# Products into an unread bank in the run-out and ahead of the first expert, counted out per gap of TensorE

### What does this kernel compute?

```python
x = x + xattn0(layernorm(x), ctx)            # 16 heads of 64
x = x + attn0(layernorm(x))                  # rotary, 16 heads of 16
x = x + bitlinear_ffn(layernorm(x))          # quantised, hidden width 1024
x = x + xattn1(ctx, ctx, layernorm(x), mask) # masked, 16 heads of 16
x = x + attn1(layernorm(x))                  # with a bias by distance
x = x + moe(layernorm(x))                    # 32 experts, 4 per token
```

### What does the change do?

Twenty-two entries `0:warm.N` are put into `TENSOR_FINISH`, between stages. Each makes TensorE do N products of a 128x128 bf16 identity with 128x512 bf16 weights, without a wait and without a signal, into a PSUM bank that holds nothing needed at that point. The counts are 7, 9, 5, 4, 16, 4, 7, 3, 3, 4, 4, 4, 12, 4, 10, 8, 16, 2, 4, 9, 13 and 45, 193 products in all; the last 45 stand ahead of the first expert. The other engines' lists are the same as before.

```diff
 TENSOR_FINISH
...
-    2:d_tr.7 2:d_av.3 1:f_ht 2:d_r 1:f_down 3:m_out 2:d_o 0:b_xt 0:b_qkv 1:d_xt 2:c_xt 1:d_g 2:c_qkv 1:d_s.0
-    0:b_qkt 0:b_s 1:d_tr.0 2:c_s 1:d_tr.1 1:d_av.0 0:b_tr 1:d_s.1 0:b_av 1:d_tr.2 0:b_aot 0:b_wo 1:d_tr.3 2:c_tr
...
-    0:d_tr.4 1:m_xt 1:m_gu 0:d_tr.5 0:d_av.2 0:d_tr.6 1:m_out 0:d_tr.7 0:d_av.3 0:d_r 0:d_o 0:c_xt 0:c_qkv 0:c_s
-    0:c_tr 0:c_av 0:c_aot 0:c_wo 0:m_xt 0:m_gu 0:m_out
+    2:d_tr.7 2:d_av.3 1:f_ht 2:d_r 1:f_down 3:m_out 2:d_o 0:warm.7 0:b_xt 0:b_qkv 0:warm.9 1:d_xt 2:c_xt 1:d_g
+    2:c_qkv 1:d_s.0 0:b_qkt 0:warm.5 0:b_s 1:d_tr.0 2:c_s 1:d_tr.1 1:d_av.0 0:b_tr 1:d_s.1 0:b_av 1:d_tr.2
+    0:b_aot 0:b_wo 1:d_tr.3 0:warm.4 2:c_tr 1:d_av.1 1:d_s.2 2:c_av 1:d_tr.4 2:c_aot 1:d_tr.5 2:c_wo 1:d_av.2
+    1:d_s.3 2:m_xt 2:m_gu 0:f_xt 0:f_up 0:warm.16 2:m_out 1:d_tr.6 1:d_tr.7 1:d_av.3 1:d_r 0:warm.4 1:d_o
+    0:warm.7 0:f_ht 0:warm.3 1:c_xt 0:f_down 1:c_qkv 0:warm.3 0:d_xt 0:d_g 1:c_s 0:d_s.0 0:d_s.1 0:warm.4
+    0:d_tr.0 0:d_tr.1 0:warm.4 1:c_tr 0:d_av.0 1:c_av 0:d_s.2 0:d_tr.2 1:c_aot 0:d_tr.3 1:c_wo 0:d_av.1 0:d_s.3
+    0:d_tr.4 1:m_xt 1:m_gu 0:d_tr.5 0:d_av.2 0:warm.4 0:d_tr.6 0:warm.12 1:m_out 0:d_tr.7 0:d_av.3 0:d_r
+    0:warm.4 0:d_o 0:warm.10 0:c_xt 0:c_qkv 0:warm.8 0:c_s 0:warm.16 0:c_tr 0:warm.2 0:c_av 0:warm.4 0:c_aot
+    0:c_wo 0:warm.9 0:m_xt 0:m_gu 0:warm.13 0:m_out 0:warm.45
...
+            masked_begun = []
+
             def d_xt(t):
+                if t.c == TILES - 1:
+                    masked_begun.append(t)
                 pe.wait_ge(masked.sem, masked.at(t, "xn"))
...
+            def warm(t, n):
+                bank = psW[:] if not masked_begun else psB[:, 0, :]
+                for _ in range(n):
+                    mm(bank, identb[:], up_w[:, 0, 0:512], True, True)
```

More of the change, by code:

```diff
@@ L160 @@
     0:a_tr.6 1:f_up 2:d_av.2 0:a_z.6 2:d_s.3 3:m_xt 0:a_tr.7 0:a_v.0 0:a_z.7 3:m_gu 0:a_v.1 0:a_y 2:d_tr.6
-    2:d_tr.7 2:d_av.3 1:f_ht 2:d_r 1:f_down 3:m_out 2:d_o 0:b_xt 0:b_qkv 1:d_xt 2:c_xt 1:d_g 2:c_qkv 1:d_s.0
-    0:b_qkt 0:b_s 1:d_tr.0 2:c_s 1:d_tr.1 1:d_av.0 0:b_tr 1:d_s.1 0:b_av 1:d_tr.2 0:b_aot 0:b_wo 1:d_tr.3 2:c_tr
-    1:d_av.1 1:d_s.2 2:c_av 1:d_tr.4 2:c_aot 1:d_tr.5 2:c_wo 1:d_av.2 1:d_s.3 2:m_xt 2:m_gu 0:f_xt 0:f_up
-    2:m_out 1:d_tr.6 1:d_tr.7 1:d_av.3 1:d_r 1:d_o 0:f_ht 1:c_xt 0:f_down 1:c_qkv 0:d_xt 0:d_g 1:c_s 0:d_s.0
-    0:d_s.1 0:d_tr.0 0:d_tr.1 1:c_tr 0:d_av.0 1:c_av 0:d_s.2 0:d_tr.2 1:c_aot 0:d_tr.3 1:c_wo 0:d_av.1 0:d_s.3
-    0:d_tr.4 1:m_xt 1:m_gu 0:d_tr.5 0:d_av.2 0:d_tr.6 1:m_out 0:d_tr.7 0:d_av.3 0:d_r 0:d_o 0:c_xt 0:c_qkv 0:c_s
-    0:c_tr 0:c_av 0:c_aot 0:c_wo 0:m_xt 0:m_gu 0:m_out
+    2:d_tr.7 2:d_av.3 1:f_ht 2:d_r 1:f_down 3:m_out 2:d_o 0:warm.7 0:b_xt 0:b_qkv 0:warm.9 1:d_xt 2:c_xt 1:d_g
[7 more added lines that the diff above has]
+    0:c_wo 0:warm.9 0:m_xt 0:m_gu 0:warm.13 0:m_out 0:warm.45
 """)
@@ L215 @@
 """)
-STAGE_NAMES = {name for order in (TENSOR_ORDER, SCALAR_ORDER, VECTOR_ORDER, GPSIMD_ORDER) for _, name, _ in order}
+STAGE_NAMES = {name for order in (TENSOR_ORDER, SCALAR_ORDER, VECTOR_ORDER, GPSIMD_ORDER) for _, name, _ in order} | {"warm"}
 def build(nc, a):
```

### Where does the old version spend its time?

One profiled execution on the slowest core, in us unless ns is written; L12 is line 12 of the kernel. 1 busy time (PEld: TensorE's weight loads), 2 busy tenths in 40 slices (PEclk: granted clock), 3 DMA queues, 4 the chain that ended last, 5 costly groups with the idle time before them and its releaser, 6 DMA issues.

```text
span 3011.9 us, 59797 instructions
## 1 busy us (share of the span) xinstructions
PE 2823.8 (94%) x23400; PEld 2305.4 (77%) x23432; DVE 1973.5 (66%) x5687; ACT 1819.5 (60%) x4740; POOL 564.7 (19%) x620
## 2 busy tenths in 40 slices
PE   5899999999999999999999999999999999976583
PEld 4778888888888888888888888888888888854462
DVE  3345766767666667676766666776767666665584
ACT  3466666666667666666666766666666667643141
POOL 0001111111111111111110111111111111122273
PEclk9999999999999999999999999999999999986696
DMA  7301211111100111111111011111111100000398
GB/s 246 97 20 66 70 44 43 41 38 39 34 28 17 39 38 38 37 38 38 37 33 36 6 36 37 37 37 37 37 36 36 33 23 19 21 21 26 70 184 232
DMA packets 150057, 153.95 MB, mean 51 GB/s; under 512 B 34169, under 2 KB 143927, under 8 KB 148976
## 3 DMA queue, kind: packets, MB, share of 16 engines
q1 hardware_dynamic: 133264, 133.37, 14.2%
q0 software_dynamic: 15360, 12.57, 2.7%
q10 hardware_dynamic: 1152, 4.19, 0.3%
HBM read 129.14 MB, written 49.91 MB: 59 GB/s over the span
## 4 chain that ended last, share of the span: by engine, by line
PE 88%; DMA 3%; DVE 3%; SPq 2%; POOL 2%; issue 1%; ACT 1%; POOLq 0%; DVEq 0%
PE psS L677 24%; PE psW L677 19%; PE psC L677 12%; PE psB L677 9%; PE psD L677 9%; PE psW L760 4%; PE psD L937 4%; PE psC L821 1%; PE psB L821 1%; PE psB L694 1%; PE psC L694 1%; SPq L576 1%; DMA out_odd<-wv,wkT 1%; DMA cxT<-out_odd 1%; POOL out_odd L1347 1%
## 5 line engine op out<-in xcount | busy, mean ns | idle before, releaser
L677 PE MATMUL psS<-cxT,qk 128*128 128x256 f32 x2048 | 492.5, 383 | 1.8 <-ACT prA L1081 1.8
L677 PE MATMUL psW<-prTA,cx 128*128 128x256 f32 x2048 | 491.0, 383 | 0.7 <-ACT prTA L1053 0.7
L677 PEld LDWEIGHTS psW<-prTA,cx 128*128 128x128 f32 x2048 | 377.1, 190 | 62.7 <-issue 16.6
L677 PEld LDWEIGHTS psS<-cxT,qk 128*128 128x128 f32 x2048 | 369.7, 190 | 47.8 <-ACT prA L1081 2.2
L1434 DVE TENSOR_REDUCE smA<-psS 128x2 f32<-128x512 f32 x256 | 177.1, 692 | 317.0 <-PE psS L677 314.2
L1281 POOL TENSOR_TENSOR stB<-stB,neg_half 128x1 f32<-128x1 f32 x128 | 70.7, 552 | 1599.6 <-DVE stB L1404 1299.4
L1081 ACT ACTIVATE prA<-psS,smA 128x256 f32<-128x256 f32 x512 | 238.0, 470 | 193.8 <-DVE smA L1434 184.3
L1184 ACT ACTIVATE prD<-prD,smD 128x256 f32<-128x256 f32 x504 | 249.6, 498 | 26.6 <-DVE smD L1622 26.6
L1088 ACT ACTIVATE prA<-prA,smA 128x256 f32<-128x256 f32 x512 | 231.0, 502 | 10.9 <-DVE smA L1439 8.0
L1622 DVE CUSTOM_DVE_ANT_0 prD<-psD,mask_add 128x256 f32<-128x256 f32 x504 | 185.3, 420 | 63.4 <-issue 63.3
L1053 ACT ACTIVATE prTA<-psW 128x512 f32<-128x512 f32 x258 | 153.3, 594 | 96.5 <-PE psW L760 87.8
(11 more groups left out here) (283 smaller groups left out, 5997.2 us busy)
## 6 DMA issues: line engine op xcount, KB each, us to landing
cx<-in_ctx SPq DMA_DIRECT2D x32, 512.0 KB
cxT<-in_ctxT SPq DMA_DIRECT2D x64, 256.0 KB
cxD<-in_ctx SPq DMA_DIRECT2D x32, 512.0 KB, 4.2
cxTD<-in_ctxT SPq DMA_DIRECT2D x64, 256.0 KB, 4.8
expert_in<-in_c_empty_rows SPq DMA_DIRECT2D x32, 289.0 KB, 7.8
mask<-in_mask SPq DMA_DIRECT2D x64, 128.0 KB, 2.7
cx<-in_L_ffn_W SPq DMA_DIRECT2D x96, 64.0 KB
wq<-expert_in SPq DMA_DIRECT2D x17, 289.0 KB, 3.8
```

What stands on the lines that cost most here:

```text
L677: return pe.matmul(out, lhsT, rhs, start=first, stop=last, **kw)
```

### How long did it take before?

| what | before |
|---|---|
| median of 3 runs | 3013.45 us (3009.19 to 3015.57) |
| the profiled execution's own time | 3013.59 us |
| its span in the trace | 3011.9 us |
| TensorE (PE) busy, share of the span | 2823.8 us, 94% |
| mean granted clock of TensorE in the eight stretches of 25 us, 2650 to 2850 us | 0.80, 0.79, 0.69, 0.70, 0.70, 0.57, 0.50, 0.79 |
| PE busy in those same stretches | 126.8 us of 200 |
| granted clock, 2475 to 2650 us | 1.00 |
| longest wait of PE in the run-out (first expert's rows, DMA) | 11.73 us, to 2832.32 us |

### What was expected?

The prediction took the run-out to be bound by one serial chain between TensorE and other engines, with TensorE's clock falling. Products at full clock save 26 us, less 4 us for losses, so 22 us: 2991 us, range 2982 to 3003 us.

### Did it help?

The edit saved 0.6% of the run time.

The kernel after takes 2993.52 us (median of 4 runs, 2991.60 to 2995.41) against 3012.20 us (4 runs, 3009.19 to 3015.57). The ratio is 0.994, with a 95% interval of 0.9924 to 0.9956: 18.7 us less. On another chip the two were run again and gave 2992.77 against 3011.72 us, ratio 0.9932 (0.9916 to 0.9949).

The account below looks back on a forecast made before the run.

Parts of the forecast that it names:

- The clock rises to 1.00: Run-out: 193 products nobody waits for keep TensorE's granted clock at 1.00, against an average 0.69 from 2650 to 2850 us.
- At full speed the TensorE pieces of the chain take 26 us less: Run-out chain: TensorE's named pieces are 84 us; 0.61 of that at half clock is 52 us, 26 us less at full.
- 4 us are lost to overruns and to remaining half speed: Run-out: 4 us taken off the gain for products overrunning their gaps and stretches that stay at half clock.
- the forecast of 22 us: Whole kernel: net gain from the run-out, 26 us less 4 us, giving 2991 us.
- A filler takes 0.19 to 0.25 us at full speed, and the 16 ahead of the turn of probabilities 3 to 4 us of 4.94: Last tile: estimated time per 512-column product; the 16 fit a gap of 4.94 us.
- The 45 ahead of the first expert take 9 to 11 us, inside its wait for rows: End of run-out: the last 45 products fit within the 11.73 us wait for the first expert's rows.
- The way to the other side: Run-out: fillers stay at 1.2 GHz, take 87 us against some 73 us idle, push the chain: about 3030 us; slower 0.05.

### Why was the prediction right, and where its sizes were off?

The main cause of the measured gain is TensorE's clock in the run-out. Over the run-out it was granted 0.96 to 0.98 of full speed in three traces with the fillers and 0.70 to 0.75 in four others (without fillers, with 8 columns each, or with the last 45 alone), and the TensorE products on the run-out's serial chain took less time by that. With the same 193 products cut to 8 columns the clock stayed low (0.57 and 0.50 in the two stretches from 2775 to 2825 us) and the kernel took 3010.77 us against 3009.46 us of before; at full width it took 2993.52 us against 3012.20 us. For the last tile alone, the products on the chain add up to 8.8 us less, and the piece is 8.8 us shorter (40.3 to 31.5 us).

Point by point:

- *The clock rises to 1.00.* Nearly: 0.96 on average from 2650 to 2850 us, with about 18 of 200 us still at half speed, against 0.69 before. A second trace of the kernel after had 0.97.
- *At full speed the TensorE pieces of the chain take 26 us less.* This was 84 us of chain, of which 0.61 at half speed, halved. TensorE's part of the run-out's chain fell by 25.5 us on average (79.7 us in four traces without full fillers, 54.1 us in three with them). But the 0.61 was an average of the clock over all the time from 2650 to 2850 us, waits included, and not over the products on the chain, so it is in part luck that the size came out so close. In that first trace 0.78 of TensorE's time on the run-out's chain was at half speed, in the three others 0.56 to 0.76, and the products became shorter by somewhat less than half (3.63 to 1.98 us for 32 value products). Nor is all of the 25.5 us shorter time: the sum took the chain's path as fixed, and in part the path only moved from TensorE to GpSimd, whose part grew by 7.1 us. The run-out itself was 20.6 us shorter on average, and 24.6 us in the first pair of traces, whose kernel before had the slowest run-out of the four (179.3 us; a second trace had 169.1 us).
- *4 us are lost to overruns and to remaining half speed.* This is the mis-sized term: 26 less the measured 18.7 us is 7.3 us. Overruns were little of it. After most groups of fillers the trace still shows idle time before the next product. Of the 21 groups in the run-out two had none left, and in one of these four fillers, at a mean clock of 0.88, stand on the chain with 0.97 us. More was lost where the sum had no term. GpSimd, busy with sending rows, took up the last tile's normalisation 0.70 us after VectorE was done with its step, against 0.09 us before, and in two other traces with full fillers that of an earlier tile about 1.3 us after. The first two tiles ended 3.5 us later in the first pair of traces and 3.0 us on average, which isn't explained. The expert stage took 2.8 us more in the first pair, but 1.1 us less in a second: that is scatter. So the forecast of 22 us against the measured 18.7 us was right in its mechanism, and close in its size with losses in other places than it named.
- *A filler takes 0.19 to 0.25 us at full speed, and the 16 ahead of the turn of probabilities 3 to 4 us of 4.94.* They took 3.63 us, one every 0.22 us.
- *The 45 ahead of the first expert take 9 to 11 us, inside its wait for rows.* They took 12.24 us, because the clock had dropped to half just before (0.72 and 0.60 in the two stretches of 5 us from 2795 to 2805 us, while TensorE waited 3.05 us for the router's choice). That is as long as the wait itself, and it still delayed nothing: from the last router product to the first expert's it is 13.14 us with them and 13.31 us without. It brought nothing that can be measured either: without the 45 the kernel took 2993.05 us, and with the 45 alone 3007.40 us against 3009.46 us (ratio 0.9991, 0.9974 to 1.0007). The first expert's products were 1.4 us longer without them. That is less than the scatter of the stage behind them (174 to 182 us in seven traces), whose chain of waits is mostly GpSimd's additions and their transfers, so whether it is hidden there isn't shown.
- *The way to the other side: the fillers don't hold the clock and push the chain, 3030 us.* It did not happen in any run. With half of every count the clock was 0.93 to 1.00 while several tiles were in flight (2650 to 2750 us). It fell to 0.65 with the last tile alone (2775 to 2800 us), and that kernel took 3001.06 us against 3009.46 us.

### What carries over to other kernels?

Where a serial tail leaves TensorE idle and its granted clock drops, read two numbers before adding filler work: how much of the chain of waits is TensorE's own products, and how long each gap is. The gain is half of the first at most, in so far as it ran at half speed; the second bounds how many fillers go in, at the full-speed price of one. Fillers help only where the products behind them are on the chain: 148 in the run-out brought the whole gain, and 45 ahead of a stage led by transfers none that could be measured. Look also at what an engine beside TensorE does at these points: here GpSimd's sending of rows became the later of two waits, and its part of the chain grew from 7.5 to 11.5 us and more. Before sizing a gain on a stage with a wavering clock, take its length from more than one execution.

### What did the runs show of the hardware?

The clock's course is not the same in each execution of one program. Two traces of the kernel before had granted clocks of 0.70 and 0.93 from 2725 to 2750 us, and run-outs of 179.3 and 169.1 us, while thirty tiles ahead of them took 2489.45 us in both. The scatter between runs goes with the clock: of 23 runs of before on one chip (3003.97 to 3019.61 us) the five with a mean granted clock of 0.974 average 3005.8 us and the two with 0.970 average 3016.9 us. The twelve runs with full fillers in the run-out, on all chips, had a standard deviation of 2.2 us, those 23 one of 4.1 us. With the clock held up the time was steadier as well as shorter.

The number of instructions did not hold the clock. From 2800 to 2825 us the kernel with 8-column fillers issued 127 products and was busy for 13.06 us, against 44 products and 9.59 us in the kernel before; both had 0.50. The stretch in the kernel before:

```profile
2800.00:2825.00 25.00, 9.59 (x44) 6.90 (x44) 10.88 (x47) 1.13 (x4) 1.95 (x3) 0.50 0.01 5
```

The Trainium skill says in "TensorE: Matmul & The Clock Gate", section "What's actually happening", that the default state is throttled and activity releases the throttle. By that rule, the traces agree: filling the gaps with products whose results nobody reads took the average over the run-out from 0.70 to 0.96.
